# A mixture-of-experts feed-forward: the second layer's output by slots instead of by channels

**Trace summary.** How to read it: one execution, slowest core, us unless ns; L and a number is a source line. 1 busy time by engine, 2 the same in 40 slices (tenths; PEclk the granted TensorE clock), 3 DMA queues, 4 the chain that set the end, 5 groups by cost and what they waited for, 6 DMA issues and landing times.

```text
span 916.0 us, 15462 instructions
## 1 busy us (share of the span) xinstructions
PE 811.7 (89%) x5395; PEld 586.2 (64%) x5395; DVE 698.9 (76%) x1645; ACT 597.9 (65%) x970; POOL 265.4 (29%) x290
## 2 busy tenths in 40 slices
PE   5654759999999997899999999999999999998554
PEld 4553629878999986445545555555454489998544
DVE  5997958997899974478888888888885577776553
ACT  5886956752454452477878787878786678886424
POOL 3335037650365555002121212121212222211300
PEclk9886969999999988899999999999999999999976
DMA  6558976600232211734343444344425067776199
GB/s 195 141 153 223 232 174 215 213 26 1 88 124 79 73 62 61 255 116 139 128 139 128 139 139 139 135 139 139 139 79 177 10 222 268 272 250 221 31 389 360
DMA packets 65912, 142.35 MB, mean 155 GB/s; under 512 B 9498, under 2 KB 39438, under 8 KB 60588
## 3 DMA queue, kind: packets, MB, share of 16 engines
q1 hardware_dynamic: 46684, 92.16, 30.6%
q0 software_dynamic: 13280, 38.93, 14.2%
q10 hardware_dynamic: 5872, 10.29, 2.9%
HBM read 76.15 MB, written 69.46 MB: 159 GB/s over the span
## 4 chain that ended last, share of the span: by engine, by line
PE 71%; DVE 7%; DMA 6%; issue 3%; ACT 2%; POOL 2%; SPq 0%; ACTq 0%; POOLq 0%; DVEq 0%
PE banks L1572 23%; PE banks L1550 23%; PE banks L1482 6%; PE banks L1474 3%; DMA out_dram<-planar 3%; PE banks L1421 3%; PE banks L1356 2%; PE banks L1348 2%; PE banks L1529 2%; DVE hi L982 2%; PE banks L1587 2%; PE banks L1413 1%; DVE m L989 1%; DMA rows<-slot_rows 1%; ACT planar L829 1%
## 5 line engine op out<-in xcount | busy, mean ns | idle before, releaser
L1572 PE MATMUL banks<-h_hl,w_hl 128*128 128x512 f16 (+1 forms) x1344 | 252.3, 326 | 1.8 <-DVE y L1265 1.6
L1550 PE MATMUL banks<-x_hl,w_hl 128*128 128x512 f16 (+1 forms) x1344 | 253.3, 327 | 0.0
L622 POOL DMA_INDIRECT token_y<-y_rows,number x88 | 100.7, 1144 | 405.4 <-DVE y_rows L1289 381.1
L1248 DVE TENSOR_TENSOR h_hl<-h,h_hl 128x512 f16<-128x512 f32 (+1 forms) x200 | 114.9, 575 | 106.0 <-ACT h L775 102.9
L1572 PEld LDWEIGHTS banks<-h_hl,w_hl 128*128 128x128 f16 x1344 | 126.7, 98 | 95.2 <-issue 6.0
L1550 PEld LDWEIGHTS banks<-x_hl,w_hl 128*128 128x128 f16 x1344 | 128.1, 99 | 80.4 <-issue 1.5
L773 ACT ACTIVATE h_hl<-banks,unit_all 128x512 f16<-128x512 f32 x128 | 99.5, 778 | 89.6 <-PE banks L1550 87.5
L775 ACT ACTIVATE h<-banks,unit_all 128x512 f32<-128x512 f32 x128 | 98.6, 770 | 0.0
L610 POOL DMA_INDIRECT slot_rows<-ut,slot x56 | 58.3, 1042 | 69.6 <-DVE slot L1105 56.2
L1482 PE MATMUL banks<-wv,fc 128*128 128x256 f32 x288 | 71.4, 379 | 0.0
L773 ACT ACTIVATE h_hl<-banks,unit_free 128x208 f16<-128x208 f32 x96 | 50.5, 526 | 24.5 <-PE banks L1550 16.8
(11 more groups left out here) (186 smaller groups left out, 1515.8 us busy)
## 6 DMA issues: line engine op xcount, KB each, us to landing
w_hl<-w_kept SPq DMA_DIRECT2D x24, 1024.0 KB, 5.1
w_raw<-in_w SPq DMA_DIRECT2D x16, 1024.0 KB, 6.6
w_kept<-w_hl SPq DMA_DIRECT2D x16, 1024.0 KB, 9.4
slot_rows<-ut POOLq DMA_DIRECT2D x8, 1590.0 KB, 26.2
work<-in_x SPq DMA_DIRECT2D x18, 512.0 KB, 3.9
token_y<-ut POOLq DMA_DIRECT2D x6, 1536.0 KB, 7.2
y_in<-token_y SPq DMA_DIRECT2D x18, 512.0 KB, 8.6
out_dram<-planar ACTq DMA_DIRECT2D x18, 512.0 KB, 6.0
```

The source lines that it names most:

```text
L622: pool.indirect_dma_start(out=token_y[:, :], out_offset=bass.IndirectOffsetOnAxis(number[s % KEEP][0:tile_p, j:j + 1], 0), in_=y_rows[s % ...
L1248: dve.tensor_tensor(lo_part, whole, hi_part, ALU.subtract).then_inc(h_lo, 1)
L1550: last = pe.matmul(o, w1_hl[b][:, wp, u, f * P:(f + 1) * P], x_hl[s % 2][:, xp, u, 0:width(s)], start=n == 0, stop=n == 5)
L1572: last = pe.matmul(banks[:, 3 + u, 0:width(s)], w2_hl[b][:, wp, f, u * P:(u + 1) * P], part[:, hp, 0:width(s)], start=f == 0 and wp + hp = ...
```

**Starting point.**

| | before |
|---|---|
| median of 3 runs | 917.73 us |
| the profiled execution: its time / its span | 917.71 / 916.0 us |
| busy: TensorE, VectorE, ScalarE, GpSimd | 811.7, 698.9, 597.9, 265.4 us |
| 461 to 551 us (own steps): TensorE, VectorE, ScalarE busy of 90.0 us | 90.00, 72.60, 68.27 us |
| granted TensorE clock in that stretch | 1.00 |
| 821 to 851 us: TensorE busy of 30 us, granted clock | 26.73 us, 0.94 |
| 371 to 850 us: TensorE's idle time ahead of the rows' transposes, ended by their load | 2.9 us, once |
| chain that ended last: `down` (L1572), `up` (L1550) | 23%, 23% of the span |

**Computes.**

```python
logits = x @ gate_w + gate_b                      # x: layer-normalised t
probs = softmax(logits); idx = argmax(probs); prb = probs[idx]
buf = zeros((E, C, D)).at[idx, pos_safe].set(x, mode='drop')
hmid = relu(einsum('ecd,edf->ecf', buf, w1) + b1[:, None, :])    # 256 -> 1024
ybuf = einsum('ecf,efd->ecd', hmid, w2) + b2[:, None, :]         # 1024 -> 256
y = nan_to_num(ybuf[idx, pos_g] * (prb * kept)[:, None])
t = t + y
```

**Change tried.** In the own steps `down` now holds the activation blocks (128 slots) stationary and streams the weights, 256 columns at a time. The result lies with slots on partitions, four blocks of 128 slots x 256 channels in the same two banks. VectorE alone empties them (`keep_own`), with the scale and a bias row that is loaded for every expert on all partitions, and writes the output rows directly; ScalarE multiplies these in place. `turn_y`, `keep_y0` and `keep_y1` remain for the free steps. Two loads also change place: `load_w1(1)` is issued before the waits for the scatters and the first rows, and the first two token blocks of the last stage (`load_y`), with their wait for scattered outputs, come behind the loads of the last free steps.

```diff
+            load_w1(1)
             sp.wait_ge(placed, PLACED * NCH)
             sp.wait_ge(logits, NCH)
...
+            def load_b2(e):
+                if e >= 2:
+                    sp.wait_ge(own_kept, 2 * EXPERT_STEPS * (e - 1))
+                sp.dma_start(b2_row[e % 2][:, :], b2_rows[:, e, :]).then_inc(b2_loaded, 16)
...
             for s in range(FIXED, STEPS - 2):
                 load_rows(s + 2)
                 load_free_weights(s - FIXED + 2)
-                if s == FIXED + E:
-                    for b in range(2):
-                        sp.wait_ge(y_out[b], written_to(FIXED + E, b))
-                    for k in range(SURE):
-                        load_y(k, k, None)
+            for b in range(2):
+                sp.wait_ge(y_out[b], written_to(FIXED + E, b))
+            for k in range(SURE):
+                load_y(k, k, None)
...
-                    last = act.activation(y_rows[s % 2][0:tile_p, j, :], banks[0:tile_p, 7, jj * C:(jj + 1) * C],
+                    part = y_rows[s % 2][0:tile_p, j, :]
+                    last = act.activation(part, banks[0:tile_p, 7, jj * C:(jj + 1) * C] if s >= FIXED else part,
                                           ACT.Copy, scale=prob[s % KEEP][0:tile_p, j:j + 1])
...
+            def keep_own(s):
+                e = s // EXPERT_STEPS
+                dve.wait_ge(down_done, s * KF + KF)
+                if s >= 2:
+                    dve.wait_ge(y_out[s % 2], written_to(s, s % 2))
+                if s % EXPERT_STEPS == 0:
+                    dve.wait_ge(unit_steps, e * UNITS + UNITS)
+                    dve.wait_ge(b2_loaded, 16 * (e + 1))
+                for r in range(2):
+                    dve.scalar_tensor_tensor(y_rows[s % 2][:, 2 * r:2 * r + 2, :],
+                                             banks[:, 3 + r, :].rearrange("p (j c) -> p j c", c=C),
+                                             unit_of(e, SY), b2_row[e % 2][:, :].unsqueeze(1).broadcast_to([P, 2, C]),
+                                             ALU.mult, ALU.add).then_inc(own_kept, 1)
...
-                    if f == 3 and s:
+                    if f == 3 and 0 < s <= FIXED:
+                        keep_own(s - 1)
+                    if f == 3 and s > FIXED:
                         keep_y1(s - 1)
...
+                if s < FIXED:
+                    for j in range(SJ):
+                        if f == 0 and j % 2 == 0 and s:
+                            pe.wait_ge(own_kept, 2 * (s - 1) + j // 2 + 1)
+                        for wp, hp in ((0, 0), (0, 1), (1, 0)):
+                            last = pe.matmul(banks[:, 3 + j // 2, j % 2 * C:(j % 2 + 1) * C],
+                                             part[:, hp, j * P:(j + 1) * P], w2_hl[b][:, wp, f, :],
+                                             start=f == 0 and j % 2 == 0 and wp + hp == 0,
+                                             stop=f == KF - 1 and j % 2 == 1 and wp == 1)
+                    last.then_inc(down_done, 1)
+                    return
...
-                    if s and f in (4, 6) and (f - 4) // 2 < rounds(s - 1):
-                        turn_y(s - 1, (f - 4) // 2)
+                    if s > FIXED and f == 4:
+                        turn_y(s - 1, 0)
```

More of the change, by code:

```diff
@@ L127, in unrolled, with program @@
                 stage(k, k % turn, lambda d, k=k: k // d)
-def program(nc, x, wT, b_qv, gate_w, gate_b, w1, w2, b12T, fwd, inv, out):
+def program(nc, x, wT, b_qv, gate_w, gate_b, w1, w2, b12T, b2_rows, fwd, inv, out):
     ctx = ExitStack()
@@ L238, in program @@
         h_hl = [sb(f"h_hl{b}", [P, 2, STEP], F16, two) for b in range(4)]
+        b2_row = [sb(f"b2_row{b}", [P, C], F32, two) for b in range(2)]
         y32 = sb("y32", [P, KC, STEP], F32, two)
@@ L342, in program @@
         down_done = sem("down_done")
+        b2_loaded = sem("b2_loaded")
+        own_kept = sem("own_kept")
         y0_kept = sem("y0_kept")
@@ L473, in _ @@
             load_rows(1)
+            def load_b2(e):
+                if e >= 2:
+                    sp.wait_ge(own_kept, 2 * EXPERT_STEPS * (e - 1))
+                sp.dma_start(b2_row[e % 2][:, :], b2_rows[:, e, :]).then_inc(b2_loaded, 16)
+            load_b2(0)
+            load_b2(1)
             for s in range(FIXED):
-                if s % EXPERT_STEPS == 0:
+                if s and s % EXPERT_STEPS == 0:
                     load_w1(s // EXPERT_STEPS + 1)
@@ L482, in _ @@
                     load_w2(s // EXPERT_STEPS + 1)
+                    if 0 < s < FIXED - 2:
+                        load_b2(s // EXPERT_STEPS + 1)
             sp.wait_ge(w1_stored, 16 * E)
@@ L779, in keep_y0 @@
                 act.wait_ge(down_done, s * KF + KF)
[L780 to L783, removed]
+                if s > FIXED:
+                    act.wait_ge(y_turned, s - FIXED)
                 rec = unit_rec(s)
@@ L790, in scale_y @@
                 tile_p = tiles(s)[1]
-                if s >= 2 and r == 0:
+                if s >= FIXED:
                     act.wait_ge(y_out[s % 2], written_to(s, s % 2))
-                act.wait_ge(y_turned, rounds_to(s) + r + 1)
+                    act.wait_ge(y_turned, s - FIXED + 1)
+                else:
+                    act.wait_ge(own_kept, 2 * s + r + 1)
                 act.wait_ge(prob_done, s + 1)
@@ L1256, in rest_h @@
                     dve.scalar_tensor_tensor(lo_part, whole, 0.0, hi_part, ALU.max, ALU.subtract).then_inc(h_lo, 1)
+            def keep_own(s):
[11 more added lines that the diff above has]
+                                             ALU.mult, ALU.add).then_inc(own_kept, 1)
             def keep_y1(s):
                 dve.wait_ge(down_done, s * KF + KF)
[L1260 to L1263, removed]
+                if s > FIXED:
+                    dve.wait_ge(y_turned, s - FIXED)
                 rec = unit_rec(s)
@@ L1564, in down @@
                         pe.wait_ge(w_lo, (s // EXPERT_STEPS + 1) * 2 * W_PARTS)
[L1565 to L1568, removed]
+                    if s == 0:
                         pe.wait_ge(plan_steps, 1)
+                    if s > FIXED:
+                        pe.wait_ge(y0_kept, s - FIXED)
+                        pe.wait_ge(y1_kept, s - FIXED)
+                if s < FIXED:
[9 more added lines that the diff above has]
+                    return
+                if f == 0 and s == FIXED:
+                    pe.wait_ge(own_kept, 2 * FIXED)
                 for u in range(KC):
@@ L1578, in turn_y @@
                 tile_p = tiles(s)[1]
[L1579 to L1583, removed]
+                pe.wait_ge(y0_kept, s - FIXED + 1)
+                pe.wait_ge(y1_kept, s - FIXED + 1)
+                if s > FIXED:
+                    pe.wait_ge(y_scaled, rounds_to(s))
                 for jj in range(2):
@@ L1603, in _ @@
                     if e < E and (s % EXPERT_STEPS, f) in BOUND_SLOTS:
-                        if s > 1:
-                            pe.wait_ge(y_scaled, rounds_to(s - 1))
                         bound(e, BOUND_SLOTS.index((s % EXPERT_STEPS, f)))
@@ L1680 @@
                                 a[f + "b2"].reshape(E, KC, P).transpose(2, 0, 1).reshape(P, E * KC)], 1),
+        "b2_rows": np.broadcast_to(a[f + "b2"].reshape(1, E, C), (P, E, C)),
         "fwd": fwd, "inv": inv,
```

**Effect.** Run time went down by 1.8%.

The changed kernel takes 901.01 us, the median of four runs (900.16 to 901.99); the kernel before took 918.25 us in four runs beside them (916.22 to 918.79). The ratio is 0.982, with a 95% interval of 0.9803 to 0.9838: about 17 us less. The profiled execution took 901.99 us, the slowest of the four; its span is 900.3 us against 916.0.

What follows compares the result with a forecast made beforehand. The prediction took TensorE to bound the sixteen own steps, without a gap. Its sum was 917.7 - 13.9 + 1.5 + 1.5 - 3.5 + 0.2, about 903.5 us, range 899 to 909, with faster given 0.95.

Steps and rivals of the forecast that it cites:

- 16 x 8 transposes: Own steps, TensorE: two rounds of four transposes per step, 0.43 us a round, leave the chain; 13.9 us less.
- Smaller matmuls: Second layer of the own steps: twelve 256-column matmuls take 1.30 us where six of 512 took 1.29; 1.5 us more.
- VectorE's two passes: Own steps: emptying both result banks, about 0.8 us a pass, stalls TensorE 0 to 0.2 us a step; 1.5 us more.
- The path by which the kernel could have ended slower: Own steps: VectorE over 1.2 us late to both banks every step, 21 us lost, about 923 us; slower given 0.03.
- The moved load of the last stage's first blocks: End of free steps: scatter wait moves behind the last rows' request, removing a 2.9 us stall and slow matmuls; 3.5 us less.
- The earlier load of expert 1's weights: Before the own steps: competes with the last scatters and first rows; up to 1 us lost or nothing, 0.2 in the sum.

**Why the prediction was right, and where its terms were off.**

The changed kernel takes 901.01 us against 918.25; 903.5 was predicted, with a range of 899 to 909.

**The main cause: 16 x 8 transposes left a TensorE that had no idle time.** The prediction took 13.9 us for them, since they lay on the chain of a stage in which TensorE was busy for 90.00 of 90.0 us. With the transposes put back into the changed kernel as work that nothing waits for, the own steps' stretch grew by 13.1 us for 30 of the 32 rounds (0.437 us each, 13.98 us for all), and the kernel was 2.3 us below the kernel before instead of about 17. So it is their time on TensorE that is gained, not the pass and the waits that ScalarE lost. Right, in size too.

**Smaller matmuls give a little back.** The prediction took 1.5 us for issuing the same columns as twice as many matmuls and twice as many weight loads. With the kernel before split in this way and nothing else changed, the stretch grew by 1.7 us and the kernel took 921.3 us against 918.84. A group of twelve takes 1.310 us where six took 1.295, though 768 more weight loads of 0.098 us each (75 us in sum) are issued: they fit behind matmuls that last 0.109 us from start to start. Right.

**VectorE's two passes: the failed step, on the safe side.** VectorE now empties both result banks alone, and the prediction charged 1.5 us for TensorE waiting for it: "with steps 0.87 us shorter I expect 0 to 0.2 us of stall a step, 1.5 us in all." No stall is to be seen: TensorE is busy for 90.00 of 90.0 us in the own steps of the changed kernel as well. A pass lasts 0.74 us and the second starts 0.66 us after the first, so the two took 1.41 us and not 1.6. The prediction had taken 0.8 us each from the pass they replace, a whole 512-element `tensor_scalar` of 0.81. They end 0.14 to 0.44 us ahead of the moment at which TensorE needs the second bank, in all fifteen own steps whose banks another own step reuses. The order of events was read rightly, the size of a pass was not. The path by which the kernel could have ended slower (VectorE over 1.2 us late in every step) never came near: the extra 0.6 us of VectorE per step went into idle time that it had at that place.

**The moved load of the last stage's first blocks: the mechanism was right, the time after the stall was sized too small.** This load, and its wait for scatters, stood ahead of the request for the last step's rows. The prediction took 3.5 us for a stall of 2.9 us and the slow matmuls behind it. Moved alone, in the kernel before, it made that part of the span 4.8 us shorter (125.1 to 120.3) and the kernel 4.1 us faster (2.5 to 5.9); in the changed kernel up to 7 us hang on it (127.2 with both moved loads put back, 120.1 without, by one trace each). The 3.5 us leave 0.6 for the slow matmuls. In the kernel before, the stretch from the last rows' transposes to the full pace took 4.64 us, against 3.07 in the changed kernel: 1.6 us. Against the whole kernel's 4.1 us the 3.5 are within the interval, but partly by luck, since the last stage took 1.7 us back in that run and the prediction had no term for it. The stall itself can be longer: with both moved loads put back in the changed kernel, TensorE stood still for 4.3 us, and then a clock of 0.56 was granted over 7 us and matmul groups of 1.07 us took 2.08.

**The earlier load of expert 1's weights: a gain where a loss was feared.** The prediction saw only the competition with the scatters, "up to 1 us lost, or nothing". Put back in the changed kernel, it costs 1.4 us at the start of the own steps: the two new bias loads stand ahead of it in SyncE's queue (0.97 us), and VectorE then waits 0.7 us for the weights to land. In the kernel before, without the bias loads, moving it changes nothing (38.7 us against 38.9). So, by one trace each, it pays for the bias loads, which the prediction had left out of the sum; within the change the two cancel.

In sum, for the profiled pair: -14.0 for the transposes, +1.9 for the small matmuls (128 groups of 0.0146 us), 0 for VectorE, -4.8 for the token blocks' load, 0 for the bias loads and expert 1's load together, and +1.4 in the last stage: -15.5, where the two spans differ by -15.7. That the predicted total came within 3 us is in part luck: two terms were too cautious, by 1.5 and 1.3 us, and the 1.4 us of the last stage, for which the prediction had no term, went the other way. Why the last stage grew stays open. It took 59.0 to 59.3 us in three of the kernels measured and 60.6 to 61.0 in the five others. Either part of the change alone gave the longer one: 60.9 with only the token blocks' load moved in the kernel before, 61.0 with only the own steps changed and that load in its old place. In the three the chain of waits ran through four output stores, in the five through the loads of the token blocks (42.3 us in the changed kernel), and TensorE was granted 0.67 to 0.72 of its clock in the three and 0.60 to 0.64 in the five. Which of these is cause and which effect, no run isolates.

**What to carry to other kernels.**

In a stage where one engine has no gap, look for work that can be taken off it: here it came back at full value, 0.437 us for each round of four transposes. The way to prove it is to put the same work back where nothing waits for it. If a product's two operands can change roles so that the result comes out in the layout that is needed, the transposes can go; count the narrower matmuls and their weight loads against them. Here these cost 1.9 us against 14. And a wait in a queue of requests delays all that stands behind it: put requests in the order in which their data is needed, and move the ones that wait for something else to the end.

**What the runs showed of the hardware that was not expected.**

- Weight loads of full 128x128 tiles hid behind matmuls of the whole array, even at one load of 98 ns for each matmul of 109 ns: doubling them cost 2.4 ns for each added pair of load and matmul. In the free steps, loads of 98 ns stand in the records for matmuls every 89 ns (1.07 us for twelve). The Trainium skill, page "TensorE: Matmul & The Clock Gate", section "The mechanism", states that a weight load is pulled ahead of matmuls in flight when it goes to a row group that doesn't conflict or to the background weight buffer, and further down that it overlaps with them only when the row group differs. In these runs all loads use the same 128 rows and overlap, which the first statement allows and the second doesn't.
- A stall of 4.3 us on TensorE, with 1.00 of the clock granted before it, was followed by a clock at its lower level, 1.2 GHz: 0.56 granted over 830 to 837 us, and 0.77 over 823 to 838. After the stall of 2.9 us in the kernel before, 0.85 was granted over the 11 us from 839 us on. The length of the gap alone understates what such a wait costs.
- A second input, a bias row broadcast over two blocks of 256, did not make VectorE's pass over a bank longer: a pass took 0.74 us (1.41 us for two that overlap), against 0.81 us for one pass with two per-partition scalars.
